# Side items behind the value products in the steps of an attention kernel

**Trace summary.** How to read it: one execution, slowest core, us unless ns; L and a number is a source line. 1 busy time by engine, 2 the same in 40 slices (tenths; PEclk the granted TensorE clock), 3 DMA queues, 4 the chain that set the end, 5 groups by cost and what they waited for, 6 DMA issues and landing times.

```text
span 1517.8 us, 30666 instructions
## 1 busy us (share of the span) xinstructions
PE 1385.6 (91%) x11940; PEld 589.2 (39%) x11940; DVE 1160.3 (76%) x3058; ACT 738.8 (49%) x998; POOL 969.1 (64%) x441
## 2 busy tenths in 40 slices
PE   4699553699999999999999999999999999999996
PEld 3577442233333333333333333333333333333335
DVE  6433377788888888888888888888888888888754
ACT  4433132355555545555555555555554555554553
POOL 2011210077777787778777877787778777888860
PEclk9798576599999999999999999999999999999999
DMA  3000100000000000000000000000000000000000
GB/s 104 1 2 1 56 0 0 1 1 8 8 9 17 9 8 9 17 9 8 9 18 8 9 8 18 9 10 10 20 10 8 13 14 8 24 8 8 9 8 28
DMA packets 37680, 20.08 MB, mean 13 GB/s; under 512 B 27552, under 2 KB 32544, under 8 KB 37408
## 3 DMA queue, kind: packets, MB, share of 16 engines
q1 hardware_dynamic: 37536, 18.11, 4.7%
HBM read 16.79 MB, written 1.18 MB: 12 GB/s over the span
## 4 chain that ended last, share of the span: by engine, by line
PE 75%; DVE 10%; POOL 2%; ACT 1%; issue 1%; POOLq 0%
PE ps L729 26%; PE ps L605 9%; PE ps L705 7%; PE ps L711 7%; PE ps L708 7%; PE ps L688 5%; DVE junk L1204 3%; PE ps L621 3%; PE ps L648 2%; PE ps L663 2%; PE ps L717 2%; PE ps L630 2%; POOL accP L1430 2%; DVE arena L1279 2%; PE ps L637 1%
## 5 line engine op out<-in xcount | busy, mean ns | idle before, releaser
L1430 POOL TENSOR_TENSOR accP<-accP,big 128x1024 f32<-128x1024 f32 x316 | 745.7, 2360 | 90.8 <-ACT big L961 54.2
L1204 DVE CUSTOM_DVE_ANT_0 junk<-ps,dist 128x512 f16<-128x512 f32 x1024 | 665.2, 688 | 173.0 <-PE ps L605 173.0
L961 ACT ACTIVATE big<-ps 128x1024 f32<-128x1024 f32 x512 | 496.7, 1022 | 526.3 <-PE ps L711 381.9
L731 PE MATMUL ps<-big,arena 128*64 128x512 f32 x1024 | 485.1, 596 | 0.0
L729 PE MATMUL ps<-big,arena 128*64 128x512 f32 x1024 | 485.1, 596 | 0.0
L1279 DVE TENSOR_REDUCE arena<-big 128x64 f32<-128x256 f32 x512 | 278.5, 597 | 6.7 <-POOL accP L1419 6.7
L1426 POOL TENSOR_TENSOR accP<-big 128x1024 f32<-128x1024 f32 x32 | 75.6, 2361 | 248.2 <-ACT big L961 248.2
L605 PE MATMUL ps<-arena 64*128 64x512 f16 x1024 | 201.2, 389 | 16.5 <-DVE mx L1204 14.9
L729 PEld LDWEIGHTS ps<-big,arena 128*64 128x64 f32 x1024 | 130.6, 137 | 216.4 <-issue 154.1
L705 PE MATMUL ps<-arena 64*128 64x512 f16 x1024 | 194.9, 377 | 0.0
L711 PE MATMUL ps<-arena 64*128 64x512 f16 x1024 | 194.8, 377 | 0.0
(11 more groups left out here) (186 smaller groups left out, 1375.9 us busy)
## 6 DMA issues: line engine op xcount, KB each, us to landing
rec_b<-rec_row SPq DMA_DIRECT2D x62, 128.0 KB, 3.0
BK<-in_bk SPq DMA_DIRECT2D x32, 52.0 KB
big<-in_w SPq DMA_DIRECT2D x1, 1536.0 KB, 6.1
diag<-in_diag SPq DMA_DIRECT2D x8, 128.0 KB
out<-x SPq DMA_DIRECT2D x4, 256.0 KB, 2.3
dist<-in_dist SPq DMA_DIRECT2D x1, 992.0 KB, 5.0
den_c<-den_sb SPq DMA_DIRECT2D x62, 2.0 KB, 2.0
rec_row<-rec_c SPq DMA_DIRECT2D x62, 2.0 KB, 1.8
```

Of the source, the lines that this page charges most:

```text
L731: nc.tensor.matmul(PV[64:128, :], V1[:, a, J, 64:128], PS[:, place(s), 1, :], start=J == 0, stop=J == NT - 1).then_inc(pv_done, 1)
L961: nc.scalar.activation(PS[:, place(s), :, :], ps[:, b:b + 2, :], ACT.Exp).then_inc(exp_done, 1)
L1204: nc.vector.tensor_tensor_reduce(out=junk[:, g % MXB, :], in0=ps[:, 5 + g % MXB, :], in1=dist[:, c0:c0 + 512], scale=1.0, scalar=-3.0e38, ...
L1430: nc.gpsimd.tensor_tensor(accP[:, u % 2, :, :], accP[:, u % 2, :, :], PS[:, place(s), :, :], ALU.add).then_inc(sum_pool, 1)
```

**Starting point.**

- median of 3 runs: 1522.86 us (1518.92 to 1526.62)
- the profiled execution's own time: 1519.56 us
- its span: 1517.8 us
- TensorE busy (share of the span): 1385.6 us (91%)
- VectorE busy: 1160.3 us (76%)
- GpSimd busy: 969.1 us (64%)
- ScalarE busy: 738.8 us (49%)
- mean granted TensorE clock: 0.948 of full speed

**Reference program.**

```python
xn = layer_norm(x, ln_gamma, ln_beta)
q, k, v = heads(xn @ Wq), heads(xn @ Wk), heads(xn @ Wv)
att = jnp.einsum('bhid,bhjd->bhij', q, k) / DIM_HEAD ** 0.5
att = att + alibi_bias(S, N_HEADS)[None]      # -slope[h] * |i - j|
p = jax.nn.softmax(att, axis=-1)
out = jnp.einsum('bhij,bhjd->bhid', p, v)
out = out.transpose(0, 2, 1, 3).reshape(B, S, INNER) @ Wo
```

**Change tried.** On TensorE the side item of a step is issued behind the four value products of the step instead of in front of them. The numbers of the items, their banks and the order of work on all other engines stay as they are.

```diff
                 scores(s + 1)
                 if late_pair(K) is not None:
                     maxima(late_pair(K))
-                if side_item(K):
-                    item(side_item(K))
                 if K:
                     values(s - 2)
                     values(s - 1)
+                if side_item(K):
+                    item(side_item(K))
             values(NS - 2)
             values(NS - 1)
```

**Forecast.** The prediction took TensorE to bound the second attention (busy 91% of the span). It added 45 us of stalls behind key and query items, over seven head pairs, to 1523 us and predicted 1565 us, range 1543 to 1577.

**Outcome.** Run time went up by 1.4%.

The changed kernel took 1541.82 us (median, 1541.20 to 1545.74) against 1520.89 us for the kernel before (median of 4): ratio 1.0141, 95% interval 1.0101 to 1.018.

What follows compares the result with a forecast made beforehand.

Steps and rivals of the forecast that it cites:

- That TensorE bounds the steps and the change removes no work: Second attention: TensorE, busy for 91% of the span, bounds the kernel; the side item costs it the same in either place.
- The chain and the steps that it hits: Steps behind key and query items: the second pair of maxima waits for ScalarE's copies, VectorE's low half and one maximum.
- Value, mask-row, denominator and output items: These side items are freed early enough by ScalarE or by one VectorE operation; nothing was counted for them.
- ScalarE's start on the item: After the item's products in the second attention: ScalarE starts on an item 0.40 us after TensorE's next product.
- the second pair 3.0 us into the step: Step behind a query item: low part from about 1.6 us, with it (0.6) and one maximum (0.7) about 3.0 us.
- The stall forecast: Next step's second pair: about 1.15 us behind a query item, 0.65 behind a key item; diagonal steps hide some 0.4.
- the 45 us forecast: Stalls behind four key and four query items for each of seven head pairs: 7 x (3 x 0.65 + 0.25 + 3 x 1.15 + 0.75).
- a sooner start of ScalarE: Rival: ScalarE takes the item sooner, its bank's release comes in time, time stays at 1523 us; chance within 0.5%: 0.07.
- nothing is given back: Second attention: the change removes no TensorE work, and the sum holds only added stalls, with no saving.

**Why the direction was right and the size wrong.**

**The main cause.** Behind the value products a key or query item ends at the end of its step, so its release (ScalarE's high half, for queries a scaled copy ahead of that, then VectorE's low half) falls into the next step. VectorE takes that step's first maxima only behind the low half, and TensorE's second pair of maxima waits for the item's bank and for the bank of the first of those maxima, since these two come next in the rotation of three. That wait is 0.91 us behind 21 query items, 0.46 us behind 7 and 0.32 us behind 21 key items (the 7 query items and another 7 key items, which cost nothing, stand ahead of diagonal steps, whose key tiles lie in their own block of queries and which have more products ahead of the second pair): 29.1 us in all. Less some 2.7 us saved elsewhere, that is the 26.4 us by which the stretch of the steps (from the first step's start to the last step's start) grew, from 1171.04 to 1197.48 us. With key and query items alone put back in front the time was that of the kernel before (1513.77 against 1517.17 us, ratio 0.9984, 0.9951 to 1.0017); with the query items alone behind it was 1547.29 us; and with all items behind, but the query's high half written first, so that VectorE could begin one ScalarE copy earlier, it was 1523.84 us. (The 1547.29 us is the median of four: the two with a mean granted clock of 0.952 and 0.953 took 1541.5 and 1541.2 us.)

Of the two locks, the item's bank and the first maximum's, the second opens last. In one step behind a query item of the changed kernel the first pair starts at 777.88, the low half ends at 779.55 and so frees the item's bank, the first maximum's result is read until 780.15, and the second pair starts at 780.30. If only the item's own bank counted, the second pair could start at about 779.70, and the wait in this step would be 0.30 us and not 0.90 us (an estimate from these rows). No kernel was run in which VectorE takes the first maxima ahead of the low half, or one with a fourth bank, so this division is read and not tested. The order in which VectorE takes the work agrees with what the Trainium skill says in "PSUM — Partial Sum Buffer", section "Engine vs sequencer instructions", that its queue is strictly first in, first out; the trace bears it out: the first maximum starts at 779.47, right behind the low half at 778.86, though its products began at 777.88.

**That TensorE bounds the steps and the change removes no work: right.** TensorE was busy for 1168.41 of the 1171.04 us before, so a wait of TensorE went to the end in full.

**The chain and the steps that it hits: right.** The prediction had the second pair wait for ScalarE's copies, VectorE's low half and one maximum, in the steps behind key and query items alone, and that is the wait measured. Value, mask-row, denominator and output items cost nothing behind the value products, as counted: with these alone behind, the time didn't move.

**The step that failed, a term that was mis-sized: ScalarE's start on the item.** The prediction put it 0.40 us behind TensorE's next product, read off one query item of the kernel before, and carried it over to the new place. Behind the value products it is 0.11 us (median of 28 query items, and of 28 key items). The 0.40 us wasn't the time until the item was done: ScalarE was still in the two exponentials of that step. The timeline of the kernel before shows it:

```profile
764.57 1.94 ACT L961 ACTIVATE big<-ps 128x1024 f32<-128x1024 f32 x2 [2.40 <-PE ps L711]
```

They filled ScalarE until the item's first copy started at 766.39 (their row runs to 766.51, a little into it), and that copy's row shows no idle time before it. Of the 32 query items of the whole kernel, ScalarE waited for the products of only 4 before the change (all in the part ahead of the steps), and of all 32 after it. The same line of the profile, what ended ScalarE's idle time before L923 (total us, times), before and after:

```profile
  PE ps L621: 9.7, 4
```

```profile
  PE ps L621: 58.5, 32
```

So each chain was taken about 0.3 us too long. For a query item the forecast had the second pair 3.0 us into the step, and it came at 2.75 us (777.55 to 780.30): ScalarE's start was 0.30 us sooner, its two copies took 1.18 us as counted, the low half 0.61 us where 0.6 was taken, and from the first maximum's start to the pair's it was 0.83 us where some 0.8 was taken. For a key item the forecast was 0.5 us less, for the missing copy, which measured 0.59 us.

The stall forecast and the delay measured are 0.65 against 0.32 us for a key item, 1.15 against 0.91 for a query item, 0.75 against 0.46 in the diagonal step, and 0.25 against nothing for a key item ahead of a diagonal step, where the chain now just fits. Over seven head pairs, each with three plain and one diagonal step of either kind, that is 7 x (3 x 0.33 + 0.25 + 3 x 0.24 + 0.29) = 15.8 us of the 45 us forecast. (On 1523 us those 45 us make 1568 us; the prediction says 1565 us and doesn't say why.) The prediction had named a sooner start of ScalarE as the way in which the cost might vanish altogether; it came, but covered the chain whole only for the key items ahead of diagonal steps.

**What was left out: the waits that the old place had.** The prediction took it that nothing is given back. Some items in front waited for the bank of an early maximum of their own step, for example a key item whose products began 0.47 us behind the second pair (760.20 and 760.67), where others began 0.31 us behind it. The waits of weight loads between 420 and 1470 us show it for key and query items (L621), value items (L630) and denominators (L648) before the change (total us, times, longest); after it none of the three lines is left:

```profile
PEld ps L621 <- DVE mx L1204: 12.7, 30, 0.4
PEld ps L630 <- DVE mx L1204: 10.2, 24, 0.4
PEld ps L648 <- DVE mx L1204: 8.5, 20, 0.4
```

Weight loads overlap products, so only a part of these waits was lost time. With key and query items back in front and the rest behind, the stretch is 1167.52 us, 3.5 us shorter than before, nearly all of it in steps with a value or mask-row item or just behind a mask-row item; in the time it can't be told from nothing. The 2.7 us of the full change are only what is left over between 29.1 and 26.4 us, so that 45 - 15.8 - 2.7 = 26.5 us comes out by construction; the 15.8 us are measured.

**From 26.4 us in the stretch to 20.9 us in the medians.** The profiled executions differ by only 22.0 us, since the parts ahead of and behind the steps came out 4.4 us shorter in the profiled execution after. In these parts the granted clock differs. The part behind the start of the last step, before and then after (length, busy time of PE, PEld, DVE, ACT, POOL, the granted clock, DMA):

```profile
1464.90:1517.80 52.90, 39.80 (x258) 24.64 (x256) 24.76 (x55) 24.05 (x42) 5.94 (x4) 0.96 0.07 21
1488.56:1539.80 51.24, 38.17 (x258) 23.01 (x256) 23.96 (x55) 24.04 (x42) 5.96 (x4) 1.00 0.07 21
```

The same 258 products took 1.6 us longer at 0.96 than at 1.00, nearly all of the 1.7 us. Ahead of the steps the clock was 0.75 before and 0.76 after, and the same products took 177.37 against 175.31 us, 2.1 of the 2.8 us. Ahead of the steps the two kernels are the same, so that difference is one between executions. Behind them it may be, or not: with key and query items back in front that part took 52.92 us, again at 0.96, and in the kernels whose steps wait it was 51.2 to 51.3 us at 0.99 to 1.00. One profile of each kernel doesn't settle that. The executions are better compared at a like clock: at a mean of 0.951 the kernel before took 1516.26 and 1516.48 us, and at 0.951 and 0.952 the changed kernel took 1541.20 to 1542.03 us, some 25 us more.

**What to carry to other kernels.**

When work is moved later on the engine that bounds the kernel, follow its result to the buffer's release and see who wants that buffer next; in this kernel the same products, some 1.8 us later, cost up to 0.91 us a step because three banks rotate through an engine that works in order. Before a distance from one trace is carried over as a latency, look whether the consumer's row shows idle time before it: if it doesn't, the distance is the consumer's own backlog and tells nothing of the latency. And where an item has two copies of which only one holds up the next engine, that one goes first: here this took some 15.5 us out of the stretch.

**What the runs showed that had not been expected.**

ScalarE starts on an item's result 0.42 us behind the start of the item's last pair of 512-column products (777.23 and 777.65), far sooner than the 0.62 us that the kernel before suggests (765.77 and 766.39), where it was held by its own work. And work that is the same in two kernels, that ahead of the steps, ended at 290.66 us in one execution and at 293.86 us in another, at a mean granted clock of 0.76 and 0.75. This is more than some effects that one would like to read from a single pair of spans; distances within a step repeat to about 0.01 us.
